# Row halves of the first eight input chunks on two DMA queues, in a time-mixing kernel with a second projection

### What is the reference?

```python
# x: (4, 4096, 1024) f32; six weight matrices 1024 x 1024
h = layernorm(x)
r, k, v = sigmoid(h @ Wr.T), h @ Wk.T, h @ Wv.T
scale = exp(t * log(sigmoid(decay)))           # per feature, t = 0..4095
state = cumsum(k * v / max(scale, 1e-10), axis=1) * scale
x = x + rmsnorm(r * state) @ Wo.T
lil = up_aux @ (lora_up @ (lora_down @ down_aux))
x = x + layernorm(x) @ (W + lil).T + b
```

### What does the change do?

The first eight chunks are each loaded as two transfers of 64 rows, one on SyncE's queue and one on ScalarE's, all issued at the start with no waits between them. The constants go after chunk 2. The first K and V weight tiles no longer wait for chunk 0. Chunks 5 to 7 are copied from PSUM by VectorE in place of ScalarE, with a semaphore of their own. 28 products of zeros (into bank 6) run before the first turn, and five between turns 0 and 1 and between turns 1 and 2.

```diff
+        def wait_turned(e, c):
+            if 5 <= c < 8:
+                e.wait_ge(v_ev, c - 4)
+            else:
+                e.wait_ge(a_ev, c + 1 if c < 5 else c - 2)
...
-            e.dma_start(out=cst[:], in_=cst_h).then_inc(d_cst, 16)
-            x_load(0)
-            e.dma_start(out=ident[:], in_=id_h).then_inc(d_id, 16)
-            x_load(2)
-            e.wait_ge(d_x[0], 16)
-            x_load(4)
-            e.wait_ge(d_x[2], 16)
-            x_load(6)
+            for c in range(8):
+                e.dma_start(out=x_tile(c)[0:64], in_=x_pre[c * 128:c * 128 + 64, :]
+                            ).then_inc(x_sem(c)[0], 16)
+                if c == 0:
+                    e.dma_start(out=ident[:], in_=id_h).then_inc(d_id, 16)
+                elif c == 2:
+                    e.dma_start(out=cst[:], in_=cst_h).then_inc(d_cst, 16)
...
-            for _ in range(24):
-                e.matmul(bank(0), warm[:, 0:128], warm[:], start=True, stop=True)
+            def zeros(count):
+                for _ in range(count):
+                    e.matmul(bank(6), warm[:, 0:128], warm[:], start=True, stop=True)
+
+            zeros(28)
             turn(0)
+            zeros(5)
             turn(1)
+            zeros(5)
             turn(2)
...
             def stats(c):
                 s, n = x_sem(c)
                 e.wait_ge(s, n)
+                if c < 8:
+                    e.wait_ge(d_xh[c], 16)
...
+            for c in range(5, 8):
+                e.wait_ge(p_t, c + 1)
+                e.tensor_copy(lnT_chunk(c),
+                              turn_bank(c).rearrange("p (k t) -> p k t", k=8)
+                              ).then_inc(v_ev, 1)
             for n in range(NP):
...
-            x_load(1)
-            x_load(3)
+            for c in range(8):
+                e.dma_start(out=x_tile(c)[64:128], in_=x_pre[c * 128 + 64:c * 128 + 128, :]
+                            ).then_inc(d_xh[c], 16)
...
-            e.wait_ge(d_x[1], 16)
-            x_load(5)
             normalise(0)
             for c in range(1, 8):
                 normalise(c)
-                if c == 1:
-                    x_load(7)
-                evacuate(c - 1)
+                if c < 6:
+                    evacuate(c - 1)
...
-            evacuate(7)
...
-            e.wait_ge(d_x[0], 16)
             weights(WK, Wk_h, 0, d_wk)
             weights(WV, Wv_h, 0, d_wv)
```

More of the change, by code:

```diff
@@ L107, in build_nc @@
         d_x = [sem(f"d_x{k}") for k in range(8)]
+        d_xh = [sem(f"d_xh{k}") for k in range(8)]
         d_wk = [sem(f"d_wk{k}") for k in range(8)]
@@ L127, in build_nc @@
         v_sq = sem("v_sq")
-        v_uk, v_uv = sem("v_uk"), sem("v_uv")
+        v_uk, v_uv, v_ev = sem("v_uk"), sem("v_uv"), sem("v_ev")
         v_car = sem("v_car")
@@ L298, in block_ready @@
             def block_ready(q):
-                e.wait_ge(a_ev, 4 * q + 4)
+                wait_turned(e, 4 * q + 3)
             def turn(c):
@@ L305, in turn @@
                 if 4 <= c < 8:
-                    e.wait_ge(a_ev, c - 3)
+                    wait_turned(e, c - 4)
                 elif 8 <= c < 23:
                     e.wait_ge(v_uv, 2)
-                    e.wait_ge(a_ev, c - 1)
+                    wait_turned(e, c - 2)
                 elif c == 23:
@@ L313, in turn @@
                 else:
-                    e.wait_ge(a_ev, c)
+                    wait_turned(e, c - 1)
                     if c >= 29:
@@ L323, in turn_second @@
                 e.wait_ge(a_ap2, g + 1)
-                e.wait_ge(a_ev, min(30 + g, 32))
+                wait_turned(e, min(29 + g, 31))
                 if g >= 1:
@@ L359, in tensor_program @@
             e.wait_ge(v_kc, 3)
-            for _ in range(24):
-                e.matmul(bank(0), warm[:, 0:128], warm[:], start=True, stop=True)
+            def zeros(count):
+                for _ in range(count):
+                    e.matmul(bank(6), warm[:, 0:128], warm[:], start=True, stop=True)
+            zeros(28)
             turn(0)
+            zeros(5)
             turn(1)
+            zeros(5)
             turn(2)
-            e.wait_ge(a_ev, 2)
+            wait_turned(e, 1)
             e.wait_ge(d_wk[0], 16)
@@ L371, in tensor_program @@
             turn(4)
-            e.wait_ge(a_ev, 4)
+            wait_turned(e, 3)
             proj_half(bank(0), WK, 0, 0, 1)
@@ L381, in tensor_program @@
             turn(7)
-            e.wait_ge(a_ev, 6)
+            wait_turned(e, 4)
+            wait_turned(e, 5)
             proj_half(bank(1), WK, 0, 1, 0)
             proj_half(bank(5), WV, 0, 1, 0)
-            e.wait_ge(a_ev, 8)
+            wait_turned(e, 7)
             proj_half(bank(1), WK, 0, 1, 1).then_inc(p_k, 1)
@@ L513, in tensor_program @@
                 if i == 0:
-                    e.wait_ge(a_ev, 23)
+                    wait_turned(e, 22)
                 proj(bank(6), WK, m, 4 + b).then_inc(p_k, 1)
@@ L757, in scalar_program @@
         def scalar_program(e):
-            def x_load(c):
-                e.dma_start(out=x_tile(c)[:], in_=x_pre[c * 128:(c + 1) * 128, :]
-                            ).then_inc(x_sem(c)[0], 16)
             def staging_free(c):
```

### What did one profiled run look like?

The page is one execution under the profiler, slowest core; times in us unless marked ns, Lnnn a source line. Parts: engine busy times, 40 slices in busy tenths (PEclk is TensorE's granted clock), DMA queues, the critical chain, the costliest instruction groups (busy, mean ns, idle before and its releaser), DMA issues.

```text
span 455.7 us, 7321 instructions; the slowest of 8 cores (454.1 to 455.7 us)
## 1 busy us (share of the span) xinstructions
PE 435.3 (96%) x2380; PEld 211.7 (46%) x2380; DVE 303.3 (67%) x526; ACT 168.5 (37%) x182; POOL 109.1 (24%) x170
## 2 busy tenths in 40 slices
PE   7499999999999999999899999999999999998996
PEld 2365444444444444444444444444444444444553
DVE  1837654365555888886595865767667657675776
ACT  1776654454434643331523424214032142121240
POOL 0871101166666312211220210010000100101220
PEclk9699999999999999999999999999999999999999
DMA  7999822546564935431021111211303102112014
GB/s 192 237 214 194 212 93 50 156 142 157 190 184 142 273 94 169 137 112 48 1 92 30 65 47 46 93 47 47 120 23 134 59 36 93 46 49 93 1 45 186
DMA packets 15957, 49.59 MB, mean 109 GB/s; under 512 B 2202, under 2 KB 2202, under 8 KB 15920
## 3 DMA queue, kind: packets, MB, share of 16 engines
q1 hardware_dynamic: 9072, 31.51, 20.1%
q0 software_dynamic: 6272, 15.52, 15.5%
q10 hardware_dynamic: 576, 2.10, 1.7%
HBM read 47.32 MB, written 8.39 MB: 122 GB/s over the span
## 4 chain that ended last, share of the span: by engine, by line
PE 86%; DVE 4%; issue 3%; ACT 3%; DMA 2%; POOL 1%; DVEq 0%; SPq 0%; ACTq 0%; POOLq 0%
PE PS L345 53%; PE PS L472 12%; PE PS L492 11%; PE PS L318 4%; DMA XT<-x_pre 2%; PE PS L337 2%; PE PS L454 2%; PE PS L329 2%; ACT lnc L769 1%; PE PS L438 1%; ACT lnT L777 1%; DVE bn L567 1%; DVE X L672 1%; ACT lnc L813 1%; DVE bn L568 1%
## 5 line engine op out<-in xcount | busy, mean ns | idle before, releaser
L345 PE MATMUL PS<-lnT,WK 128*128 128x512 bf16 x496 | 115.1, 379 | 0.0
L345 PE MATMUL PS<-lnT,WV 128*128 128x512 bf16 x496 | 115.0, 379 | 0.0
L803 ACT ACTIVATE TH<-PS 128x512 f32<-128x512 f32 x32 | 19.1, 598 | 163.1 <-PE PS L345 163.1
L345 PEld LDWEIGHTS PS<-lnT,WK 128*128 128x128 bf16 x496 | 47.8, 98 | 59.8 <-issue 3.8
L345 PEld LDWEIGHTS PS<-lnT,WV 128*128 128x128 bf16 x496 | 47.9, 98 | 55.4 <-issue 0.4
L345 PE MATMUL PS<-lnT,WR 128*128 128x512 bf16 x256 | 60.5, 379 | 0.0
L472 PE MATMUL PS<-WO,yT 128*128 128x512 bf16 x256 | 57.9, 379 | 0.0
L492 PE MATMUL PS<-WF,ln2T 128*128 128x512 bf16 x256 | 57.7, 379 | 0.0
L769 ACT ACTIVATE lnc<-XT,nb,rs 128x1024 bf16<-128x1024 f32 x27 | 33.5, 1240 | 39.1 <-POOL nb L899 39.1
L777 ACT ACTIVATE lnT<-PS 128x1024 bf16<-128x1024 bf16 x32 | 32.5, 1023 | 40.9 <-PE PS L318 40.8
L609 DVE SCALAR_TENSOR_TENSOR KP<-ET,cE,PS 128x1024 f32<-128x1024 f32 x16 | 20.5, 1280 | 37.5 <-PE PS L345 30.9
(11 more groups left out here) (98 smaller groups left out, 444.8 us busy)
## 6 DMA issues: line engine op xcount, KB each, us to landing
XT<-x_own SPq DMA_DIRECT2D x18, 512.0 KB, 4.7
XR<-x_own SPq DMA_DIRECT2D x14, 512.0 KB, 3.2
out<-X SPq DMA_DIRECT2D x14, 512.0 KB, 2.7
XT<-x_pre SPq DMA_DIRECT2D x10, 512.0 KB, 8.9
X<-WfT POOLq DMA_DIRECT2D x8, 512.0 KB, 4.8
WK<-WkT POOLq DMA_DIRECT2D x8, 256.0 KB, 12.9
WV<-WvT POOLq DMA_DIRECT2D x8, 256.0 KB, 14.9
WR<-WrT POOLq DMA_DIRECT2D x8, 256.0 KB, 5.1
```

Of the source, the lines that this page charges most:

```text
L345: ins = e.matmul(psum, W[:, m * 1024 + kc * 128: m * 1024 + (kc + 1) * 128], lnT[:, o:o + 512], start=(kc == 0), stop=(kc == 7))
```

### How long did it take before?

| | |
|---|---|
| time, median of 3 runs | 458.0 us (457.15 to 458.33) |
| profiled execution | 457.43 us, span 455.7 us |
| TensorE busy | 435.3 us, 96% of the span |
| VectorE, ScalarE, GpSimd busy | 67%, 37%, 24% |
| chain that ended last | TensorE 86%, VectorE 4%, issue 3%, ScalarE 3%, DMA 2% |

### What happened to the run time?

The edit cost 0.8% of the run time.

The changed kernel took 461.4 us (median of 6 runs) beside 457.9 us for the kernel before: a ratio of 1.008, 95% interval 1.0069 to 1.0091. It is 3.5 us slower. The profiled execution's span is 459.0 us, against 455.7 us. These are lines of its page: the span, TensorE's row, and the chain that ended last by engine and by line.

What follows compares the result with a forecast made beforehand. The start before 36.4 us was taken to hang on chunk 0, then chunk 7; TensorE bounds the rest. Chunk 7's earlier turn gains 0.6 to 3.1 us on the kernel before's 457.9 us, giving 455.7 us, range 452.6 to 458.6 us.

Steps and rivals of the forecast that it cites:

- nothing is won or lost: After 36.4 us, in TensorE's steady loop: TensorE is the limit, so the start's gain or loss passes to the end unchanged.
- about 4 us sooner: At the start: with both halves at the head of two queues, chunk 0 lands about 4 us sooner than before.
- 24.5 to 27 us: Saturated transfers at the start: chunk 7 lands then, once eight chunks and four to six weight tiles are written.
- the same 4.8 us from landing to turn: End of the start: chunk 7's turn follows its landing as chunk 0's did, at 29.3 to 31.8 us, not 32.42 us.
- the sum: Transfers before chunk 7 lands: 4.19 MB of chunks plus four to six weight tiles, 5.24 to 5.77 MB together.
- charged it half: Weight tiles in the start's transfers: each counted as 0.26 MB, beside eight chunks of 4.19 MB together.
- strongest rival: Start: weights take a third of transfers, chunk 7 turns near 33.8 us, TensorE at half clock; 459.6 us; slower: chance 0.13.

### Why was the prediction wrong?

**The cause.** Nearly all of the loss of 3.5 us comes from one line of the change, the first K and V weight tiles issued at the start in place of after chunk 0. With that wait put back and all else left as changed, the kernel took 458.7 us, 1.0009 of the kernel before (0.9993 to 1.0025); with that wait taken from the kernel before and nothing else, 461.1 us, 1.0067 (1.0051 to 1.0083). The tiles' transfers push back chunks 1 to 4: VectorE began on chunk 4 at 23.19 us in place of 17.79, and TensorE's whole products began at 39.68 us in place of 36.36. The other cores show the same: VectorE began on chunk 4 at 21.8 to 23.2 us in place of 16.0 to 18.3, and on six of the eight cores of the changed kernel the whole products follow 16.5 us after that (on the others 16.7 and 17.8 us). From there on nothing is won or lost, as was predicted. The halves have a small part in the loss: alone they raise the mean span of the eight cores (first to last instruction) from 455.0 to 456.1 us, where the early tiles alone raise it to 458.4 us and the whole change to 458.7 us; with the old loads put back into the change it is 457.7 us.

**What was right.** Chunk 0 did come about 4 us sooner: VectorE began on it at 6.15 us in place of 10.48, and its turn came at 10.93 us in place of 15.26. Chunk 7 was forecast to land at 24.5 to 27 us. Its last half was issued by 7.3 us and the slowest transfer of chunks 6 and 7 took 19.7 us, so it was there by 27.0 us.

**The step that failed.** The prediction let the start hang on the last chunk: chunk 7 lands, and its turn follows "with the same 4.8 us from landing to turn" as for chunk 0, at 29.3 to 31.8 us. It came at 35.74 us. The 4.8 us was read from chunk 0, which meets idle engines. Chunk 7 met a queue: VectorE began on it only at 30.28 us, at least 3 us after it had landed and with no wait for a transfer, because it had got chunk 3 at 20.79 us and chunk 4 at 23.19 us, and then worked through chunks 4 to 7 and the decay constants one after the other. Nor did the start hang on chunk 7's landing. The chain of waits runs through a half of chunk 4 (issued at 5.13 us, 17.83 us on its way), VectorE's work on chunks 4 and 5, and the turn of chunk 5 at 31.04 us; from there to the whole products TensorE waits only 0.19 us. The kernel before had hidden this bound: its chunks 1 to 4 were there before VectorE was ready for them, so chunk 0 looked like the only one that mattered. Its trace did speak against the 4.8 us: VectorE began on its chunk 7 at 25.06 us, and the turn came 7.4 us later, at 32.42 us, with no wait of TensorE's just ahead of it.

**Why the sum missed it.** The prediction added up the MB that must be written by the time of the last chunk, and there the order drops out: by 25 us the weights had moved 1.09 MB before and 1.05 MB after. By 15 us they had moved 0.04 and 0.58 MB, and the chunks were 0.95 MB behind. The tile's price was mis-sized too: in the first 20 us of the changed kernel the weights' queue took 27.5% of the engines' time for 0.79 MB, 7.0 us a MB, and the two chunk queues 60.2% for 3.37 MB, 3.6 us a MB. By that, a weight tile of 0.26 MB as written (twice that as read) costs an estimated 1.8 us, as much as a chunk of 0.52 MB with 1.9 us, and the prediction charged it half. As a delay for each tile the 1.8 us did not hold: with one tile issued early the mean span of the cores was 458.6 us, with two, as in the change, 458.7 us, and with four 460.1 us.

**The other side, as named.** The prediction's strongest rival, weight tiles that take a full third of the transfers from the start and give 459.6 us, was the right way with the wrong chunk and too small a price. Between 5 and 10 us the weights took 58.6% of the engines' time in the changed kernel, and the chunks moved 0.49 MB there in place of 1.47. These are the stretches: us, busy time by engine, granted clock, DMA share, GB/s. First 5 to 10 us before:

```profile
5.00:10.00 5.00, 5.00 (x18) 1.78 (x16) 0.00 (x0) 0.00 (x0) 0.00 (x0) 1.00 1.02 294
```

And the changed kernel:

```profile
5.00:10.00 5.00, 5.00 (x22) 2.00 (x20) 1.65 (x4) 2.16 (x3) 1.43 (x3) 1.00 0.98 175
10.00:15.00 5.00, 1.92 (x15) 0.86 (x13) 1.35 (x3) 0.57 (x1) 0.00 (x0) 1.00 1.04 265
15.00:20.00 5.00, 1.06 (x9) 0.99 (x10) 1.94 (x6) 2.95 (x3) 3.15 (x6) 0.64 1.03 281
20.00:25.00 5.00, 4.91 (x29) 3.08 (x27) 3.25 (x9) 2.56 (x4) 1.91 (x5) 0.67 0.95 220
```

DMA is as full as before, but GB/s from 5 to 10 us fell from 294 to 175, since the weights' bytes are the dear ones. The granted clock fell from 1.00 (2.4 GHz) to a mean of 0.64, part of the stretch at 1.2 GHz, after TensorE had stood idle for 6.33 us ahead of turn 1: the zeros after turn 0 did not carry it over. With the weights waiting again TensorE was idle for 2.24 us there, and the clock stayed at 1.00 until 20 us.

The Trainium skill, page "DMA: Bandwidth & Descriptors", section "Queues, rings and completion order", says that each DMA engine takes turns between the queues that have work, packet by packet. This trace does not show equal turns: a weights' packet and a chunk's packet took much the same engine time, 0.20 us (27.5% of 20 us on 16 engines, 432 packets) and 0.19 us (ScalarE's queue: 35.9%, 602 packets), but between 5 and 10 us the weights' queue moved 204 packets and the chunk queues 99 and 94. In a kernel with only the K tile issued early the weights' queue moved 141 there, the chunk queues 156 and 181. Whether a packet of the profile is a packet in the page's sense is not shown.

**Where the halves' gain went.** With the halves alone, the weights waiting as before, the kernel took 458.8 us, 1.0014 (0.9998 to 1.0029). Chunks 0 to 2 came 3.9, 2.7 and 1.9 us sooner, and TensorE could not use it: it then waited 2.36 us for the first V tile, which now lay behind all eight chunks and landed 14.8 us after its issue, at 22.6 us; chunks 3 and 4 came 0.9 and 1.3 us later. So both orders tried here starve someone: the tiles first, and chunks 1 to 4 are late; the chunks first, and the V tile is. The Trainium skill, page "DMA: Bandwidth & Descriptors", section "Rules for kernel authors", advises against splitting a transfer by partitions, since both halves run on the same engines. The time with the halves alone, 458.8 against 457.9 us, agrees that nothing is gained by it over the eight chunks.

**Zeros and VectorE's copies.** With chunks loaded whole as before and the weights early, the kernel that also had the added zeros and VectorE's copies took 460.8 us and the one without 461.1 us; with halves and waiting weights it was 458.7 and 458.8 us. In both pairs the intervals of the times overlap. The mean span of the eight cores shows a small gain: 457.7 against 458.4 us in the first pair, 455.7 against 456.1 us in the second. In the first pair the granted clock from 20 to 25 us was 0.80 to 1.00 on the eight cores with the zeros and 0.50 to 0.54 without. Zeros and copies were not tried apart, so that the gain is the zeros' is likely, but not shown.

### What carries over to other kernels?

When transfers are saturated at the start, an earlier transfer is paid for by another one: write down, chunk by chunk, who is needed when, and not only the sum of bytes at the end. Charge each transfer the engine time that its queue's rows show for a MB: here the queue that casts took 7.0 us and the others 3.6 us. That gives the right order of size, not the delay for each tile. Then follow the chunk that VectorE or TensorE waits for last, on more than one core. And a latency read from the first piece of a pipeline, which meets idle engines, isn't that of the last one.

### What did the runs show of the hardware?

- Holding one transfer back did not help while another of the same queue was still on its way: with only the K tile early the weights' queue moved 0.54 MB by 15 us, with both tiles 0.58 MB, and the times were 461.7 and 461.4 us.
- The sufferer was SyncE's queue. In the five kernels with early weights it moved 0.82 to 0.87 MB by 15 us, against 1.15 to 1.56 MB where the weights waited; ScalarE's queue fell less, from 1.57 to 1.35 MB with the change. SyncE's queue also carries the identity and the constants in small rows.
- In all five kernels with halves, VectorE starts on chunk 3 4.5 to 6.3 us after chunk 2 (12.23 to 16.76 us with the halves alone, 16.09 to 20.79 us with the change). The constants, 12 KB in 128 rows, stand just there in SyncE's queue. In the two kernels with whole chunks and early weights, chunk 2 starts 4.9 and 5.4 us after chunk 1, and there the identity, 32 KB in 128 rows, stands ahead of chunk 2. With whole chunks and waiting weights the same identity left no such gap (1.8 us). That the small rows are the cause is only argued; it was not tried.
- The zeros between the first turns went with a higher clock. With early weights and whole chunks the granted clock from 20 to 25 us was 0.80 to 1.00 on the eight cores with them, and 0.50 to 0.54 without.
